# Image attention and quantized FFN of a vision transformer, run as one loop over couples of token tiles

### What is the reference?

```python
def _L1_attn_ref(x, Wq, bq, Wk, bk, Wv, bv, Wout, bout):
    T, B, E = x.shape                       # 64, 196, 192; 12 heads of 16
    q = (x @ Wq.T + bq) * SCALING
    k = x @ Wk.T + bk
    v = x @ Wv.T + bv
    ...
    probs = softmax(einsum('bqd,bkd->bqk', q, k), axis=-1)
    attn = einsum('bqk,bkd->bqd', probs, v).transpose(1, 0, 2).reshape(T, B, E)
    return attn @ Wout.T + bout

def _L1_ffn_ref(x0, w1, b1, alpha_w1, alpha_a1, w2, b2, alpha_w2, alpha_a2):
    # quant(x, a) = round(clip(x / a, -8, 7))
    xq = quant(x0, alpha_a1.mean())
    x1 = einsum('bsd,hd->bsh', xq, quant(w1, alpha_w1)) * alpha_w1 * alpha_a1.mean() + b1   # 768 wide
    x1 = clip(gelu(x1, approximate=False), -10.0, 10.0)
    hq = quant(x1, alpha_a2.mean())
    return einsum('bsh,dh->bsd', hq, quant(w2, alpha_w2)) * alpha_w2 * alpha_a2.mean() + b2

h = h + _L1_attn_ref(_layernorm(h, axis=-1), ...)
h = h + _L1_ffn_ref(_layernorm(h, axis=-1), ...)
```

### Which lines change?

One phase stands in the place of C and D. Its loop has 49 steps' worth of couples of tiles; a step runs the attention's stages for two tiles (i = 0 and 1) and, between them, the FFN's stages for couples of 256 tokens that came out of the attention earlier. `d[k]` is the couple at stage k. The sum between the two layers stays in SBUF (`h_mid`) instead of going to HBM and back. The FFN's products use banks that the attention uses too: the up projection those of q and k, its transposes that of y, the down projection one of those of the scores; more waits keep them apart. The FFN's weights are loaded and quantized inside the first steps, on GpSimd instead of VectorE. Attention code that only moved is left out.

```diff
-        if phases > 2:
-            with nc.cleanup_on_exit():
-                phase_c(nc, t, dst[1], dst[2], bank, sem, stored[1], stored[2])
         if phases > 3:
             with nc.cleanup_on_exit():
-                phase_d(nc, t, dst[2], dst[3], bank, sem, stored[2], stored[3])
+                phase_c(nc, t, dst[1], out, bank, sem, stored[1], stored[3])
 
 
...
+        h_mid = sb("h_mid", [128, 2, 2, D])
+        xq_t = sb("xq_t", [KP, KT, N2], BF16)
+        g = sb("g", [128, 2, HJ, N2])
+        hq = sb("hq", [128, 2, HJ, N2], BF16)
...
+        up_p = [bank[1], bank[2], bank[1]]
+        down_p = bank[5][:, 0:2 * D].rearrange("p (c d) -> p c d", c=2)
...
+        def tiles(couples, i):
+            def tile(at):
+                c = couples[-(at // 2)]
+                return (2 * c[0] - 1 + at % 2, at % 2) if c else None
+            return [tile(i - k) for k in range(5)]
...
         @block.tensor
+            def up(two):
+                for j in (2 * two, 2 * two + 1):
+                    for k in range(KT):
+                        last = pe.matmul(up_p[two][:, j % 2 * N2:(j % 2 + 1) * N2], q1[:, k, j * 128:(j + 1) * 128],
+                                         xq_t[:, k, :], start=(k == 0), stop=(k == KT - 1))
+                last.then_inc(up_done, 1)
+            def body(*d):
+                for i in range(2):
+                    s0, s1, s2, s3, s4 = tiles(d, i)
...
+                        for j in range(4):
+                            rws = slice(32 * j, 32 * j + 32)
+                            if i == 0 and j == 1 and d[5]:
+                                pe.wait_ge(o_ready, d[5][0])
...
+                    if i == 1 and d[3]:
+                        n, p = d[3]
+                        pe.wait_ge(xq_ready, n)
...
+                        for c in range(2):
+                            for k in range(KT):
+                                last = pe.transpose(xt_p[:, k, c * 128:(c + 1) * 128], xq[:, c, k * KP:(k + 1) * KP],
+                                                    ident_h[:])
+                        last.then_inc(xt_done, 1)
...
+                    if s1:
+                        pe.wait_ge(yt_copied, s1[0])
+                        if i == 0 and d[4]:
+                            pe.wait_ge(gelu_ready, d[4][0] * HJ)
+                        project_qk(*s1, w_q, q_p, q_done)
...
+                    if s1:
+                        project_qk(*s1, w_k, k_p, k_done)
...
+                    if i == 1 and d[3]:
+                        pe.wait_ge(xt_copied, d[3][0])
+                        if isinstance(d[3][0], int) and d[3][0] == 1:
+                            pe.wait_ge(weights_ready, 2)
+                        if s1:
+                            pe.wait_ge(q_ready, s1[0])
+                        elif d[4]:
+                            pe.wait_ge(gelu_ready, d[4][0] * HJ)
+                        up(0)
...
+                        project_v(*s1, 0)
+                        project_v(*s1, 1).then_inc(v_done, 1)
+                    if i == 1 and d[3]:
+                        if s1:
+                            pe.wait_ge(k_ready, s1[0])
+                        up(1)
...
+                    if s3:
+                        n, p = s3
+                        pe.wait_ge(pt_copied, n * 2)
+                    if i == 1 and d[4]:
+                        n, p = d[4]
+                        pe.wait_ge(hq_ready, n)
+                        for c in range(2):
+                            for j in range(HJ):
+                                last = pe.matmul(down_p[:, c, :], hq[:, p, j, c * 128:(c + 1) * 128], q2[:, j, :],
+                                                 start=(j == 0), stop=(j == HJ - 1))
+                        last.then_inc(down_done, 1)
...
+                    if i == 1 and d[3]:
+                        pe.wait_ge(gelu_ready, (d[3][0] - 1) * HJ + 2)
+                        up(2)
+            pipeline(pe, COUPLES, 6, body)
...
         @block.scalar
+            def rescale(n, p, half):
+                G = g[:, p, 3 * half:3 * half + 3, :]
+                act.wait_ge(gelu_ready, (n - 1) * HJ + 3 * half + 3)
+                nc.scalar.activation(G, G, ACT.Identity, bias=levels[:, 2:3], scale=means[:, 3:4]).then_inc(scaled, 1)
...
+                    if i == 0 and d[4]:
+                        rescale(*d[4], 0)
...
+                        nc.scalar.copy(xq_t[:], xt_p).then_inc(xt_copied, 1)
...
+                    if i == 0 and d[4]:
+                        rescale(*d[4], 1)
...
+                        nc.scalar.activation(probs[:, p], diff[:], ACT.Exp).then_inc(p_ready, 1)
...
+                    if i == 1 and d[3]:
+                        n, p = d[3]
...
+                        if not (isinstance(n, int) and n <= 2):
+                            act.wait_ge(hq_ready, n - 2)
+                        for j in range(HJ):
+                            if j % 2 == 0:
+                                act.wait_ge(up_done, (n - 1) * 3 + j // 2 + 1)
+                            nc.scalar.activation(g[:, p, j, :], up_p[j // 2][:, j % 2 * N2:(j % 2 + 1) * N2], ACT.Gelu,
+                                                 bias=cols[:, 1, j:j + 1], scale=cols[:, 0, j:j + 1]).then_inc(gelu_ready, 1)
...
+            pipeline(act, COUPLES, 6, body)
...
         @block.gpsimd
+                        if isinstance(n, int) and n == 4:
+                            quantize(w1, q1, inv_w1, [KP, KT, HID])
+                        if isinstance(n, int) and n == 5:
+                            quantize(w2, q2, inv_w2, [128, HJ, D])
...
+                        n, p = d[3]
+                        f_steps.begin(pool)
+                        pool.wait_ge(f_mv_ready, n)
+                        f_steps.link(pool, tt(f_r[:, p], f_mv[:, p, :, 1], eps[:], ALU.add))
+                        f_steps.link(pool, tt(f_r[:, p], f_r[:, p], power[:], ALU.pow))
+                        tt(f_r[:, p], f_r[:, p], inv_a1[:], ALU.mult).then_inc(f_r_ready, 1)
...
+                    if i == 1 and d[3]:
+                        n, p = d[3]
+                        reuse(pool, hn_ready, n)
+                        tt(f_hb[:, p, 0], h_mid[:, p, 0], b2[:], ALU.add)
+                    if i == 1 and d[4]:
+                        pool.wait_ge(clipped, d[4][0] * 2)
+                        reuse(pool, down_done, d[4][0])
+                    if i == 1 and d[3]:
+                        n, p = d[3]
+                        tt(f_hb[:, p, 1], h_mid[:, p, 1], b2[:], ALU.add).then_inc(f_hb_ready, 1)
+                    if i == 1 and d[4]:
+                        n, p = d[4]
+                        ts(hq[:, p], g[:, p], 1.0, -ROUND, ALU.mult, ALU.add).then_inc(hq_ready, 1)
+            pipeline(pool, COUPLES, 6, body)
...
         @block.vector
+                dve.wait_ge(f_constants, 16 * len(f_loads))
+                nc.vector.reciprocal(inv_w1[:], alpha_w1[:])
+                nc.vector.reciprocal(inv_w2[:], alpha_w2[:]).then_inc(inverted, 1)
...
+            def body(*d):
+                for i in range(2):
+                    s0, s1, s2, s3, s4 = tiles(d, i)
...
+                    if i == 0 and d[3]:
+                        n, p = d[3]
+                        f_front.begin(dve)
+                        for c in range(2):
+                            last = nc.vector.bn_stats(f_stats[:, c, :], h_mid[:, p, c, :])
+                        f_front.link(dve, last)
+                        for c in range(2):
+                            last = nc.vector.bn_aggr(f_mv[:, p, c, :], f_stats[:, c, :])
+                        last.then_inc(f_mv_ready, 1)
...
+                        if isinstance(n, int) and n == 3:
+                            prepare_ffn()
...
+                        dve.wait_ge(hb_ready, n)
+                        m, q = d[2]
+                        reuse(dve, f_hb_ready, m)
+                        tt(h_mid[:, q, p], out_p, h_b[:], ALU.add).then_inc(mid_ready, 1)
...
+                    if i == 1 and d[4]:
+                        clip(*d[4], 0)
+                        clip(*d[4], 1)
...
+                    if i == 0 and d[3]:
+                        n, p = d[3]
+                        dve.wait_ge(f_r_ready, n)
+                        for c in range(2):
+                            last = ts(f_y[:, c, :], h_mid[:, p, c, :], f_mv[:, p, c, 0:1], f_r[:, p, c:c + 1],
+                                      ALU.subtract, ALU.mult)
+                        f_front.link(dve, last)
+                        f_front.link(dve, ts(f_y[:], f_y[:], ROUND, ROUND + QP, ALU.add, ALU.min))
+                        reuse(dve, xt_done, n, 1)
+                        ts(xq[:], f_y[:], ROUND + QN, -ROUND, ALU.max, ALU.add).then_inc(xq_ready, 1)
+                    if i == 1 and d[4]:
+                        n, p = d[4]
+                        dve.wait_ge(down_done, n)
+                        reuse(dve, hn_ready, n, 1)
```

(215 more changed lines are left out.)

497 lines of the change are left out of this document (158 added, 339 removed).

### Where does the old version spend its time?

How to read it: one execution, slowest core, us unless ns; L and a number is a source line. 1 busy time by engine, 2 the same in 40 slices (tenths; PEclk the granted TensorE clock), 3 DMA queues, 4 the chain that set the end, 5 groups by cost and what they waited for, 6 DMA issues and landing times. The chain is left out here.

```text
span 3624.7 us, 84806 instructions
## 1 busy us (share of the span) xinstructions
PE 3095.3 (85%) x28268; PEld 2601.4 (72%) x28268; DVE 2563.1 (71%) x7157; ACT 1337.0 (37%) x3352; POOL 1537.9 (42%) x3695
## 2 busy tenths in 40 slices
PE   4999999999999999994899999799999999924444
PEld 3788888888888788874566666589999999813333
DVE  4778777887777766664777777666666666566666
ACT  1343344433434334440222222234444334335554
POOL 3555555555555555550555555411111111123333
PEclk9999999999999999997999999999999999956667
DMA  3111111111111111101011111111111111122221
GB/s 84 39 35 35 37 40 40 35 34 37 40 40 33 37 37 40 40 12 26 27 33 30 33 30 33 39 36 36 36 36 37 36 37 36 30 83 68 68 68 57
DMA packets 252925, 146.05 MB, mean 40 GB/s; under 512 B 140740, under 2 KB 241732, under 8 KB 252772
## 3 DMA queue, kind: packets, MB, share of 16 engines
q1 hardware_dynamic: 252868, 145.34, 15.3%
HBM read 100.16 MB, written 38.67 MB: 38 GB/s over the span
## 5 line engine op out<-in xcount | busy, mean ns | idle before, releaser
L479 PE MATMUL bank<-a_xf_t,a_w_gu 96*128 96x256 f32 x1568 | 378.8, 385 | 7.1 <-ACT a_xf_t L762 0.7
L479 PEld LDWEIGHTS bank<-a_xf_t,a_w_gu 96*128 96x128 f32 x1568 | 284.6, 191 | 51.2 <-DVE a_gated L957 18.5
L1776 POOL TENSOR_TENSOR c_r<-c_mv,c_eps 128x1 f32<-128x1 f32 x98 | 18.5, 189 | 657.7 <-DVE c_mv L1799 657.7
L1280 PE MATMUL bank<-b_w,b_y_t 96*128 96x384 f32 x784 | 287.8, 489 | 1.7 <-ACT b_y_t L1340 1.7
L1321 ACT ACTIVATE b_gelu<-b_z 128x384 f32<-128x384 f32 x196 | 102.4, 523 | 448.6 <-DVE b_z L1447 448.6
L533 PE MATMUL bank<-a_w_tok,a_pixels 128*128 128x192 f32 x1176 | 206.0, 333 | 35.1 <-DVE keep L943 33.9
L1995 PE MATMUL bank<-d_ident,d_xq 112*96 112x112 bf16 x224 | 27.4, 304 | 238.1 <-DVE d_xq L2125 238.1
L533 PEld LDWEIGHTS bank<-a_w_tok,a_pixels 128*128 128x128 f32 x1176 | 194.8, 194 | 40.1 <-DVE keep L943 33.9
L1003 DVE TENSOR_TENSOR a_scores<-bank,a_mask 128x384 f32<-128x384 f32 x392 | 190.5, 547 | 41.9 <-PE bank L491 41.7
L1311 PE MATMUL bank<-b_w,b_g_t 128*128 128x192 f32 x1176 | 209.4, 328 | 0.7 <-ACT b_g_t L1332 0.7
L491 PEld LDWEIGHTS bank<-a_qk_t 16*128 16x128 f32 x2352 | 171.2, 187 | 44.4 <-DVE a_scores L1003 25.6
(11 more groups left out here) (316 smaller groups left out, 8717.0 us busy)
## 6 DMA issues: line engine op xcount, KB each, us to landing
residual<-a_h_new SPq DMA_DIRECT2D x49, 192.0 KB, 2.1
b_h_in<-residual SPq DMA_DIRECT2D x98, 96.0 KB, 1.9
residual<-b_h_new SPq DMA_DIRECT2D x98, 96.0 KB, 1.7
c_h_in<-residual SPq DMA_DIRECT2D x196, 48.0 KB, 2.1
c_h_res<-residual SPq DMA_DIRECT2D x196, 48.0 KB, 2.0
residual<-c_h_new SPq DMA_DIRECT2D x196, 48.0 KB, 1.9
d_h_in<-residual SPq DMA_DIRECT2D x28, 336.0 KB, 3.8
d_h_again<-residual SPq DMA_DIRECT2D x28, 336.0 KB, 3.6
```

What stands on the lines that cost most here:

```text
L479: last = pe.matmul(gu_p[j % 2][:, part * N2:(part + 1) * N2], w_gu[:, k, part, j * 128:(j + 1) * 128], xf_t[:, k, :], start=(k == 0), stop ...
L1280: last = pe.matmul(up_p[half], y_t[:, p, k, :], w1[:, k, half * HALF:(half + 1) * HALF], start=(k == 0), stop=(k == KT - 1))
```

### How long did it take before?

| | us |
|---|---|
| median of 3 runs | 3629.77 (3624.01 to 3629.85) |
| the profiled execution's own time | 3626.49 |
| its span in the profile | 3624.7 |
| last sum of phase C on VectorE begins | 3171.02 |
| TensorE matmul busy over the span | 3095.3 (85%) |
| VectorE, ScalarE, GpSimd busy | 2563.1, 1337.0, 1537.9 |
| mean granted TensorE clock, whole span | 0.937 |

### What happened to the run time?

Change in run time: +4.6%.

The merged kernel takes 3795.86 us (median, 3790.26 to 3802.73) against 3629.03 us: a ratio of 1.0464, 95% interval 1.0441 to 1.0486. It is 4.6% slower, and 182 us above the forecast.

What follows compares the result with a forecast made beforehand. The prediction took a ring of VectorE and TensorE as the bound: 49 couples of 24.26 us, 1189 us, plus about 45 us gave 1234 against 1250 us, 16 us less. It forecast 3614 us, range 3515 to 3715.

Steps and rivals of the forecast that it cites:

- the FFN's own stretch of 453 us: From 3171.02 us to the span's end, TensorE half busy at mean clock 0.68; claimed to vanish, its work moving into the attention.
- a ring of VectorE and TensorE: In the steady attention the two engines alternate, 8.13 us a tile: about 3.2 us TensorE's part, 4.9 us VectorE's.
- The sum of 24.26 us a couple: Merged loop's forecast time for two tiles: 2 x 8.13 + 2.3 + 2.0 + 3.7 us.
- 2.3 us a couple for the FFN's products on TensorE: In the odd tile's TensorE part: two thirds of the up projection, 1.0 us, and the down projection, 1.3 us.
- 5.7 us for the FFN's VectorE work and one wait: Added per couple: VectorE's 2.3 and 2.0 us, and TensorE's wait of about 1.4 us before the down projection.
- 1.4 us for the rounded hidden layer: In the odd tile, the down projection, behind k, waits about 1.4 us for clips, a bias sum and GpSimd's rounding.
- 2.0 and 2.3 us of VectorE work: Growth per couple: 2.0 us for quantizing x; 2.3 us for statistics of two tiles, output scaling and the last sum.
- 2 x 8.13 us a couple: The attention's own two tiles in the merged loop, priced at the 8.13 us a tile of the kernel before.
- the loop's two ends: Filling and draining the merged loop, with preparing the weights inside it: about 45 us by estimate.
- the way to the other side: TensorE, about 77% busy, is granted less clock: a couple takes 26 us, the kernel 3700 us; slower had chance 0.37.
- the two table loads of ScalarE: In each couple of the merged loop, claimed to fit into ScalarE's slack; no time was added for them.
- The rival causes: Put up in the experiments for the merged loop's slowness: the chain of waits, or FFN work and number formats; no chances given.

### Why was the prediction wrong?

The forecast was a small gain, 3614 us, with 3515 to 3715 as its range; the kernel took 3795.86. The main cause is TensorE's granted clock. The merged loop makes TensorE wait about 3.8 us in each couple of tiles, in waits of 0.4 to 1.4 us (0.8 us a couple in the attention before, in waits of 0.4); behind the long ones the clock falls to half for some microseconds, and the q, k and output products that run there take up to nearly twice as long. With the three long waits, and a fourth that came up once the clock was back, filled by useless matmuls of about the same length, the clock of the loop went from 0.81 to 1.00, a couple from 28.4 to 24.7 us, and the kernel from 3795.86 to 3623.94 us, 0.9987 of the kernel before (0.9977 to 0.9997). The clock is thus worth 172 us, about all that the change lost.

- **That the FFN's own stretch of 453 us would go, and its work would lengthen a ring of VectorE and TensorE, each waiting for the other: right in outline.** The sum of 24.26 us a couple was a sum at full clock, and at full clock, with the fillings in, a couple takes 24.7 us. That the two are so close is partly luck. The sum charged 2.3 us a couple for the FFN's products on TensorE, where they take 3.4 (up projection 1.8, down projection 1.15, transposes of x 0.4). It charged 5.7 us for the FFN's VectorE work and one wait, where TensorE's waits, filled or not, grew by 4.4 (from 0.8 to 5.2 us).
- **One wait of TensorE was forecast as it came:** 1.4 us for the rounded hidden layer (1.32 measured). The two other long ones, 0.9 us each for the quantized x and for the scaled output, stood in the sum as 2.0 and 2.3 us of VectorE work. All were priced as lost time only.
- **The step that failed is the price of the attention's own work in the sum: 2 x 8.13 us a couple, read where TensorE worked almost without a break at clock 1.00,** while the same sum put waits between its products. In the merged loop q takes 2.7 us a tile on average where it takes 1.5 at clock 1.00, k 2.1 instead of 1.5, and out 1.43 instead of 0.82. TensorE works 5.1 us longer in a couple than with the clock back (24.6 against 19.5 us without the filling); 3.7 of them lengthen the couple, and 1.4 only shorten its waits. By the couple, that is 49 x (28.4 - 24.26) = 203 us too little, against a miss of 182. Two other terms take back some 20 us: counted from the last sum of the phase ahead, the profiled runs spent about 57 us on the loop's two ends, where 45 were estimated, and 1280 us on the two phases before, where the prediction reckoned 1250.
- **The loss of clock was named as the way to the other side, but with 26 us a couple and 3700 us;** a slower kernel had a chance of 0.37. The cause was thus named and its price was too small. The FFN's own stretch before had shown a clock of 0.67, but with TensorE busy for only 200 of 454 us, so it warned of the fall without giving its size.
- **That the two table loads of ScalarE fit into its slack held only in part.** At the low clock the copies of p_t, which stand behind one of them, came late for the attention sum in 12 of 30 couples; with the clock back they came 0.7 us late in every couple (21.3 us in 29 couples, in the run with the longer filling).
- **The rival causes fell.** That the chain of waits sets the couple and the slow products merely lie beside it: the kernel got 64 and 172 us faster when useless work, of twice their length and of about their length, filled the long waits. That the FFN's work or the change of number format slows q and out: they ran at their old pace (0.128 us a row of q) beside all of it once the waits were filled; with only some of the waits filled, only the tile behind those got its pace back (q 1.56 us there and 2.57 in the other tile, or 1.50 and 2.50). And they ran slowly in the unmerged kernel when TensorE was made to wait 1.5 us in every tile (q 0.20 us a row, clock 0.80, kernel 3942.83 us, of whose 313 us the longer waits alone explain 106).

The pace of the ring was also read wrongly. The prediction took VectorE to set it from the reciprocal of the softmax sums up to the next y, the normalized input. But in the kernel before, TensorE transposes y (at 3042.99 us) 0.44 us after VectorE has it ready (the row below), and in the merged loop 2.7 us after on average, so TensorE sets the pace there, and its slow products lengthen the couple.

```profile
3042.18 0.37 DVE L1820 TENSOR_SCALAR c_y<-c_h_in,c_mv,c_r 128x192 f32<-128x192 f32 x1
```

The Trainium skill, "TensorE: Matmul & The Clock Gate", section "A second HAM failure mode: psum-queue depth-cycling", tells of a kernel in which TensorE idles only briefly but often, and whose clock goes to and fro between its two levels. The trace agrees: the clock goes from 1.00 to 0.50 and back twice in nearly every couple, with 58 falls in 30 couples.

What stays open is which arrangement of waits is still harmless. In the unmerged kernel one wait of 1.2 us in two tiles (17 us) left the clock at 1.00; one of 1.5 us in each tile (11 us) took it to 0.80. Length and spacing were changed together there. The longest wait alone does not decide it: in the merged loop with the longer filling, waits of 0.7 and 0.4 us, some 2.4 us apart, were followed by a slow stretch in every couple. Taking the waits out of the merged loop by another order of the work, instead of filling them, was not tried.

### What carries over to other kernels?

When a change puts short waits into a stretch where TensorE was busy without a break, price the matmuls behind each wait at both levels of the clock, and take the slow one seriously if the stretch waits for about a microsecond or more several times in each turn of its loop; waits of 0.4 us and less left the clock at 1.00 here, once the longer ones were filled. Read the clock in stretches of 1 to 3 us across the loop, not only its mean: a slow matmul with no wait in its row, directly behind one that waited, is the mark. A merged loop that removes a whole stretch can lose as much by the waits that it creates. Useless matmuls put into the waits show how much of the loss is the clock, if they are about as long as the waits: at twice that length they gave back 64 us here, at the right length 172.

### What was not expected of the hardware?

- The clock mostly falls behind the wait, not in it. In 30 couples of the merged loop it stood at 1.00 through every wait for the hidden layer and for the scaled output, and nearly always fell to 0.50 in the busy stretch behind them; of the waits for the quantized x, 15 lay wholly at 1.00 and 15 partly at 0.50. In the run with the longer filling, even useless matmuls ran at 0.50 (14 rows in 3.1 us) after waits of 0.6 and 0.4 us, and q behind them was back at full pace.
- Adding 7.0 us of matmuls to each couple, about twice the waits, still made the kernel 64 us faster.
- The scaling of x, 192 columns on VectorE, took 0.87 us on average in the FFN's own stretch and 0.38 us in the merged loop, so this part of the FFN's VectorE work got cheaper by the move; why was not tested.
